# Loads of the cross-projection, MLP chunks 1 and 2 and mod4 moved behind the last key stack's copies, and batch 0's projection, norm and chunk splits two to eight heads later

## The edit

The four loads stand in the list behind the `kstack` step of the last key group (index 15) instead of ahead of it. The high parts of MLP chunks 1 and 2 are made at indices 24 to 27 instead of 16 to 19 (their low parts two indices behind), `cproj0`, the projection of batch 0, at 23 to 26 instead of 21 to 24, and what follows from it (`x2add`, `x2turn`, the statistics, `mod` 4, `x2back`) one to two indices later. Three of four single warming products in these indices (`warm`) go.

```diff
-    loads = {13: [1, "cproj", 2], 15: ["mod4"], 21: [3, 4, 5, 6, "mod5"]}
-    highs = {2: (0, 0), 4: (0, 1), 16: (1, 0), 17: (1, 1), 18: (2, 0), 19: (2, 1)}
-    later = {21: [("cproj0", 0)], 22: [("cproj0", 1)], 23: [("cproj0", 2)], 24: [("cproj0", 3), ("x2add", 0)],
-             25: [("x2turn", 0), ("x2_st", 0), ("warm", 1)], 26: [("mod", 4), ("x2_rs", 0, 0), ("x2_rs", 0, 1)],
-             27: [("modturn", 4), ("x2_rs", 0, 2), ("x2_norm", 0), ("warm", 1)], 28: [("warm", 1)], 29: [("x2back", 0), ("warm", 1)],
-             30: [("cproj1", 0)], 31: [("cproj1", 1)]}
+    loads = {19: ["cproj", 1, 2, "mod4"], 21: [3, 4, 5, 6, "mod5"]}
+    highs = {2: (0, 0), 4: (0, 1), 24: (1, 0), 25: (1, 1), 26: (2, 0), 27: (2, 1)}
+    later = {23: [("cproj0", 0)], 24: [("cproj0", 1)], 25: [("cproj0", 2)],
+             26: [("cproj0", 3), ("x2add", 0)], 27: [("x2turn", 0), ("x2_st", 0), ("mod", 4)],
+             28: [("x2_rs", 0, 0), ("x2_rs", 0, 1), ("modturn", 4)], 29: [("x2_rs", 0, 2), ("x2_norm", 0), ("warm", 1)],
+             30: [("cproj1", 0), ("x2back", 0)], 31: [("cproj1", 1)]}
```

## The computation

```python
mods = silu(c) @ W_mod + b_mod                 # six parts of 512: "mod0" .. "mod5"
x = x + gate_a * self_attention(ln(x) * (1 + scale_a) + shift_a)
q = ln(x) @ W_qc + b_qc                        # 100 tokens, 16 heads of 32
k, v = split(ln(context) @ W_kvc + b_kvc)      # 722 context tokens
ca = softmax(q k^T / sqrt(32)) v               # cross-attention
x = x + ca @ W_cproj + b_cproj                 # "cproj"
h = gelu((ln(x) * (1 + scale_m) + shift_m) @ W_mlp1 + b_mlp1)   # mod3, mod4
x = x + gate_m * (h @ W_mlp2 + b_mlp2)         # mod5; the MLP in 16 chunks of 128
```

## Where the time went without the edit

| what | value |
|---|---|
| median of 3 runs | 261.96 us |
| the profiled execution's own time | 261.86 us |
| its span, slowest core (core 5) | 260.1 us |
| spans of the 8 cores | 256.0 to 260.1 us |
| TensorE busy | 232.6 us (89%) |
| VectorE, ScalarE, GpSimd busy | 157.5, 109.7, 62.5 us |
| chain that ended last: TensorE, VectorE, DMA | 77%, 10%, 8% |
| granted TensorE clock, core 5, mean | 0.975 |

### Its profile

How to read it: one execution, slowest core, us unless ns; L and a number is a source line. 1 busy time by engine, 2 the same in 40 slices (tenths; PEclk the granted TensorE clock), 3 DMA queues, 4 the chain that set the end, 5 groups by cost and what they waited for, 6 DMA issues and landing times.

```text
span 260.1 us, 5514 instructions; the slowest of 8 cores (256.0 to 260.1 us)
## 1 busy us (share of the span) xinstructions
PE 232.6 (89%) x2144; PEld 208.2 (80%) x2144; DVE 157.5 (61%) x375; ACT 109.7 (42%) x238; POOL 62.5 (24%) x63
## 2 busy tenths in 40 slices
PE   0499999999999999999889999199999889899992
PEld 0377777397999997899789999088999779799991
DVE  3685440284676537532968877136787477988745
ACT  2313242074335432232155554237344167488630
POOL 0120000094000000000033533117434208555600
PEclk9999999999999999999999999759999999999997
DMA  7999999800265556126005548932990698000001
GB/s 151 282 284 377 307 332 336 294 15 3 57 154 132 61 142 145 44 79 191 0 3 157 140 117 273 235 76 66 315 280 11 178 273 280 0 0 3 0 0 64
DMA packets 13775, 38.10 MB, mean 146 GB/s; under 512 B 2838, under 2 KB 5014, under 8 KB 12062
## 3 DMA queue, kind: packets, MB, share of 16 engines
q1 hardware_dynamic: 12550, 36.16, 47.9%
q10 hardware_dynamic: 1200, 1.59, 2.6%
HBM read 26.95 MB, written 0.41 MB: 105 GB/s over the span
## 4 chain that ended last, share of the span: by engine, by line
PE 77%; DVE 10%; DMA 8%; ACT 2%; issue 2%; SPq 1%; DVEq 0%; ACTq 0%
PE bank L287 11%; PE bank L772 7%; PE bank L603 5%; PE bank L872 4%; PE bank L294 4%; DMA c_raw<-in_ctx_dram 4%; PE bank L789 4%; PE bank L589 4%; DMA k_stack<-k_lo_late 4%; PE bank L604 4%; PE bank L747 4%; PE bank L605 4%; PE bank L590 4%; PE bank L591 4%; PE bank L703 2%; PE bank L618 2%
## 5 line engine op out<-in xcount | busy, mean ns | idle before, releaser
L1340 POOL TENSOR_TENSOR sums<-probs 128x300 f32<-128x300 f32 x32 | 27.4, 855 | 111.2 <-ACT probs L990 111.2
L1219 DVE TENSOR_REDUCE neg_top<-bank 100x1 f32<-100x724 f32 x32 | 28.7, 909 | 17.6 <-PE bank L747 17.5
L990 ACT ACTIVATE probs<-bank 128x300 f32<-128x300 f32 x64 | 23.5, 419 | 26.2 <-PE bank L772 24.6
L772 PEld LDWEIGHTS bank<-q_stack,k_stack 104*128 104x128 f32 x192 | 24.7, 189 | 0.6 <-issue 0.4
L772 PE MATMUL bank<-q_stack,k_stack 104*128 104x100 f32 x192 | 24.6, 265 | 0.0
L1321 POOL TENSOR_TENSOR mlp_lo<-mlp_raw,mlp_hi 128x512 fp32r<-128x512 f32 x16 | 21.6, 1372 | 10.4 <-ACT mlp_hi L894 10.4
L603 PE MATMUL bank<-c_hi,wk_hi 128*128 128x362 f32 (+1 forms) x64 | 23.0, 359 | 0.5 <-DVE k_lo L1136 0.4
L747 PE MATMUL bank<-k_stack,q_stack 96*100 96x362 f32 x64 | 16.4, 338 | 5.6 <-DMA k_stack<-k_lo_late 5.6
L604 PE MATMUL bank<-c_lo,wk_hi 128*128 128x362 f32 (+1 forms) x64 | 21.0, 329 | 0.0
L605 PE MATMUL bank<-c_hi,wk_lo 128*128 128x362 f32 (+1 forms) x64 | 20.9, 327 | 0.0
L872 PE MATMUL bank<-h_parts,mlp_hi 128*128 128x400 f32 x64 | 20.1, 368 | 0.1
(11 more groups left out here) (162 smaller groups left out, 508.9 us busy)
## 6 DMA issues: line engine op xcount, KB each, us to landing
mlp_raw<-in_w_mlp_dram SPq DMA_DIRECT2D x16, 512.0 KB, 10.0
mod_raw<-in_w_chunks_dram SPq DMA_DIRECT2D x6, 1024.0 KB, 14.6
k_stack<-k_hi SPq DMA_DIRECT2D x48, 90.2 KB, 2.2
c_raw<-in_ctx_dram SPq DMA_DIRECT2D x10, 256.0 KB, 5.0
k_stack<-k_lo SPq DMA_DIRECT2D x16, 90.2 KB, 2.1
k_stack<-k_hi_late SPq DMA_DIRECT2D x16, 90.2 KB, 4.6
wv_raw<-in_w_chunks_dram SPq DMA_DIRECT2D x2, 512.0 KB, 9.4
wq_raw<-in_w_chunks_dram SPq DMA_DIRECT2D x1, 1024.0 KB, 17.1
```

The lines of the kernel that those rows point to most:

```text
L772: mm = pe.matmul(bank[0:n, TS_BANK + t // 3, (t % 3) * N:(t % 3 + 1) * N], k_stack[:, head, at_t:at_t + n], q_stack[:, head % HPF, head // ...
L1219: dve.tensor_reduce(neg_top[:, h:h + 1], bank[0:N, M_BANKS[h % 2]:M_BANKS[h % 2] + 2, 0:HALF], AX.XY, ALU.max, negate=True).then_inc(sm["n ...
```

## Timing with the edit

The kernel now needs 2.0% more time.

The changed kernel takes 267.98 us (265.52 to 294.61 over 4 runs) against 261.97 us of the kernel before in the same comparison. The ratio is 1.0199, with a 95% interval of 1.0126 to 1.0272: it is about 2% slower, where 257.0 us and 5 us faster were forecast. (One of the runs, the 294.61, was disturbed; medians contain such runs, the ratios leave them out.)

What follows compares the result with a forecast made beforehand. TensorE was taken as the bound in the loop's second half, with one 5.57 us hole ahead of M of head 24. Gain 8.8 - 2.9 - 0.9 = 5.0 us gave 257.0 us, range 253.4 to 260.7.

Steps and rivals of the forecast that it cites:

- The wait ahead of `M` of head 24 goes: Loop's second half: with the loads away from group 2's copies, TensorE's 5.57 us idle ends; start at 163.2, full clock.
- This removes 5.6 us of wait and 3.2 us of lost clock, 8.8 us.: Ahead of and after M of head 24: idle time plus some 6.4 us of work at half speed, 8.8 us saved.
- The loads meet the next group's last low copy: Group 3, ahead of M of head 28: copy behind 2 MB of loads takes about 6.5 us, new wait 2.9 us.
- The short wait leaves the clock up: After the new wait at head 28: clock assumed to stay up; if it falls, 3.2 us return, time 260.2 us.
- 0.9 us for the crowded heads 26 to 29: Heads 26 to 29: later projection and splits crowd them, x2turn has one head of cover for x2add; cost 0.9 us.
- Strongest way to slower: Copy takes 9.5 us, wait 5.9 us with clock down, crowded heads cost 2 us: 262.4 us; chance of slower 0.06.

## Review

### Why the prediction was wrong

The forecast was 257.0 us; measured were 267.98 us against 261.97. The main cause of the measured outcome is the later part of the change: the projection of batch 0, its norm and the chunk splits pushed into heads 23 to 30. With this part alone, and all loads where they had been, the kernel took 268.44 us (ratio 1.0275), some 6.5 us more than before, where the forecast had 0.9. The part of it that is shown to cost most is one step: the last part of the norm came to stand behind VectorE's reciprocal for head 29's product with the values (`PV`). With the end of the norm moved one index ahead of it, and nothing else, the changed kernel took 264.0 us.

The second cause is that the loads, meant to start behind the last key copies, still started 1.7 us ahead of the last one (166.75 against 168.44 on the slowest core). So their new place gave almost nothing: 0.5 us by the medians (268.44 with the later part alone, 267.98 with the loads moved too) and about 2 us by the ratios, whose intervals overlap; the forecast had 5.9. Held until that copy had landed, the changed kernel took 262.01 us; with both repairs 257.29.

Point by point (`M` is TensorE's product of scores for the row maximum, and it needs the copied keys of its group of four heads; a clock of 1.00 is the upper level, 0.50 the lower):

- *The wait ahead of `M` of head 24 goes: it starts at 163.2 instead of 168.8, at full clock.* Right: 163.1 to 164.4 on the eight cores, no wait, clock 1.00.
- *This removes 5.6 us of wait and 3.2 us of lost clock, 8.8 us.* Nearly true of core 5 and too large for the kernel. In the profiled execution before, core 5 was the slowest core and had the longest wait; on the others it was 2.8 to 4.8 us. On core 5 `M` of head 28 came 5.9 us earlier (180.41, 174.56), as forecast (8.8 - 2.9), and its span grew by 1.0 us only (260.1, 261.1). The median of the eight cores gained 2.9 us there, and core 2, the slowest after, 1.0 (176.37, 175.35). With the loads really behind the copies, the gain was 6.4 us (268.44 with the later part alone, 262.01 with these loads held back too).
- *The loads meet the next group's last low copy: issued at 168.0, landed at 174.5, head 28 wants it at 171.6 and waits 2.9 us.* Right: 168.44, 175.22, 172.35 and 3.00 us on the slowest core; 2.2 to 4.3 us on the others. The Trainium skill, in "DMA: Bandwidth & Descriptors", section "Queues, rings and completion order", says that a DMA's semaphore increment lands only after every earlier write of the same DMA engine, across its queues. The trace agrees in that the copy on one engine's queue took 6.78 us behind 2 MB of loads on another's, and 2.1 us with those loads held back; no run tells this rule from loads that simply keep the DMA engines busy.
- *The short wait leaves the clock up; if not, 3.2 us go back and the time is 260.2.* It didn't. The clock fell behind the new wait on every core (0.50 at 175 to 180 on core 0), also on the one with the shortest such wait, 2.2 us. This step failed outright.
- *0.9 us for the crowded heads 26 to 29.* This is the term that was mis-sized most, and the one that turned the sign. On core 0 it is 0.51 + 0.32 + 1.43 = 2.26 us of waits and a second fall, 5 us at 0.73 and 5 us at 0.59, which is 5 x 0.27 + 5 x 0.41 = 3.4 us: 5.7 us in all. I looked at the cover of the transposes behind the projection (0.51 us; it was one head before as well, but head 25's `PV` step stood in it) and not at the order of VectorE's own list: there the norm had moved across the reciprocal for head 29, which can't start before TensorE has ended its sums (1.72 us idle), so `xn`, the normalised rows that TensorE transposes next, comes too late.
- *Strongest way to slower: 262.4 us, with the copy at 9.5 us, a wait of 5.9 us with the clock down, and crowding of 2 us.* The sum is wrong: 262.0 - 8.8 + 5.9 + 3.2 + 2.0 is 264.3 us, outside the stated range of 253.4 to 260.7. So is the weight on the copy: it took 6.8 us, and the loss came from the crowded heads together with the clock.

That the kernel with both repairs takes 257.29 us, close to the forecast of 257.0, bears out no term of the forecast's sum: this kernel has neither of the two waits for copies, and with 8.8 us removed and 0.9 added it would have come to 254.

Two other readings fell. The change drops three short products without use that only keep TensorE busy, and these are not what lets the clock fall: with them back the kernel took 268.34 us, with the same wait of 1.4 us ahead of `x2back`, the transposition of `xn`, and the fall on six of eight cores. And the norm's old place by itself isn't enough: with projection, norm and warming products back at their old heads, but chunk 1's splits on GpSimd still at heads 26 and 27, VectorE's 0.15 us steps took up to 1.20 us, TensorE waited the same 1.44 us ahead of `x2back`, and the time was 265.3 us.

What stays open: a gap of TensorE inside the transposed scores of head 26, with nothing that the profile names as releaser. It is in none of the eight cores before. After, it is in two, 1.7 us on core 2, which is the slowest; the waits view of that core, 180 to 200 us:

```profile
PE bank L772 <- issue: 1.7, 1, 1.7
```

Behind it the clock of core 2 has 0.57 at 190 to 195, one fall more than on core 0. With the loads held back the gap is in seven of eight cores (1.7 us at most), with the later part alone in four (0.9 us at most), and the slowest core of the run with only the norm moved has it too (2.3 us, span 264.5 against a median of 258.9). On core 2 an instruction packet of the DMA queue q8 is moved at 187.5, 2.4 us before the gap ends, while the loads fill the DMA engines; on core 0, without the gap, the packet comes at 185.5, 5 us before the same place. That fits code that arrives late behind the loads, but no run took it apart. The two repairs bring the time below the one before although the gap is still there.

### What to carry to other kernels

A list walked by every engine is as many orders as there are engines: when a step moves, read each engine's list around its new place, and look for a step that it now stands behind and that waits for another engine. A load "behind" a copy in program order is only behind it if its queue waits for it; the last copy here went out on another engine's queue, and one wait more was worth 6 us. Price a new wait of TensorE with the clock that falls after it: here the waits were 2 to 4 us, and a fall cost up to 3.4 us more. When a wait goes, price it on every core: what it costs the slowest core is more than the kernel gains when the other cores wait for less.

### What the runs showed of the hardware

- Short waits close together were enough for the clock to fall from 2.4 to 1.2 GHz (granted 1.00 to 0.50). On core 0 TensorE had waited 0.51, 0.32 and 1.43 us within 9 us and the clock fell at about 202. The same waits don't always do it. In the kernel with the later part alone, cores 3 and 5 had these three waits alike, and the clock fell on core 3 and stayed up on core 5; in the changed kernel it fell on six of the seven cores that had all three. With the wait of 1.44 us and without the other two (projection and norm back at their old heads) it fell on two cores of eight.
- VectorE operations of 100 x 1 elements took 0.15 us, and up to 1.20 us while GpSimd ran a 128 x 512 subtraction of 1.27 us, with both ending within 0.02 us of each other.
- A 90 KB copy from SBUF to SBUF on one engine's queue took 2.1 us alone and 6.78 us when 2 MB of loads had gone out on another engine's queue less than 2 us earlier.
